# A two-layer sparse graph attention on one core: six gathers of layer 1, in place of ten, ahead of the last store, held behind TensorE's last projection of layer 0, and a fill behind each gather of the last pairs

## The chip, the cores and the metric

The kernel runs on one core of one Trainium2 chip. The metric is the device time of one execution in microseconds (us); for the kernel before, three executions took 172.99, 176.91 and 175.71 us, median 175.71 us. A core has TensorE (PE in the profile; its weight loads are PEld), VectorE (DVE), ScalarE (ACT), GpSimd (POOL) and SyncE (SP), each with an instruction stream of its own, run in order. Streams meet only at semaphores. Plain DMAs are issued by SP here, and indirect DMAs (a gather of rows by a list of indices) by POOL.

## What is computed

`x` is 2048 x 256 in float32, `adj` a 2048 x 2048 matrix of booleans with about two true entries in a column. Both layers do the same with their own weights; only the neighbours of a node enter its softmax.

```python
q = x @ Wq.T
k = x @ Wk.T
v = x @ Wv.T
mask = adj.T
scores = where(mask, q @ k.T, -1e30)
attn = softmax(scores, axis=1)
attn = where(mask, attn, 0.0)
x = layernorm(x + attn @ v)          # twice: layer 0, then layer 1
```

## The kernel before

**Tiles.** A tile `t` is 128 nodes, so there are `T` = 16 tiles, worked on in `PAIRS` = 8 pairs: pair `p` holds tiles 2p and 2p+1. Products with Wq and Wk are folded into one matrix `M` for each layer, so that a score is the product of a row `Q` and the neighbour's own row of x. At the start the kernel packs the adjacency into words, and finds each node's neighbours: the first neighbour of each node in each of two groups of source rows (`d_row[:, t, 0]` from rows below 768, the first three pairs; `d_row[:, t, 1]` from the rest), and a list of all further neighbours of a tile's nodes (`e_row`). These index lists serve both layers.

**Gathers.** For each tile and layer POOL issues three indirect DMAs of 128 rows (128 KB) each: `direct_row(rows, t, 0)` and `direct_row(rows, t, 1)` into `xd` (line 420), and `overflow_row(rows, t)` into `xo` (line 425). Layer 0 gathers from the input `x`, layer 1 from `x1_dram` (`x1_rows` in the profile: `x_rows`), where SP stores the normalised rows of layer 0, one DMA for each of pairs 0 to 6 (line 362) and one for each of tiles 14 and 15 (line 367). 96 gathers in all, 48 in each layer. Behind most of them stands a **fill**: `rest(width)` (line 415), a memset of `width` bfloat16 columns of a scratch tile that nothing reads; `LONG` is 512 and `SHORT` is 320. Each fill waits for the fill before it (`rested`).

**What POOL waits for.** In layer 0, for the index lists. In layer 1, the rows of group 0 lie in pairs 0 to 2 of the layer before, so `direct_row(..., t, 0)` needs only the first three stores (`x1_first`) and, because it writes over `xd[:, t, 0]`, that ScalarE has read layer 0's content of it (`first_in`). The kernel runs the first `AHEAD` = 10 of these ahead of the wait for the last stores (`x1_stored`, line 473); all other gathers of layer 1 stand behind that wait: 16 into `xo`, 16 with k = 1, and the 6 left with k = 0. For each pair they are issued in the order `xo` of both tiles, then the first tile's `xd` (k = 1, then k = 0 where it was not ahead), then the second tile's.

**The other engines.** They walk through the pairs in the same order. For pair p VectorE multiplies `expanded` PSUM with `xo` (`edge_product`, line 887), then `Q` with `xd` (`product`, line 898, waits for `d_in[t][k]`), takes the top of the scores (`tops`, line 926), ScalarE takes exponents (line 571) and scales the first rows (line 579), VectorE adds the second ones (`both`, line 934), TensorE sums the rows over the neighbours (`sums`, lines 1282 and 1284), ScalarE copies the sums out, TensorE projects them with Wv (`projected`, line 1299), VectorE adds the residual (`residual`, line 951) and takes statistics, and ScalarE or VectorE normalises. TensorE also makes the queries of later pairs and of layer 1 between these (`transposes`, line 1151; `queries`, line 1166). Its order in the last pair of a layer is: `tops_of_edges` (7, tile 0), `scatter` (7, tile 1), `projected` (6, 0), `tops_of_edges` (7, tile 1), `sums` (7, 0), `projected` (6, 1), `projected` (7, 0), `sums` (7, 1), `projected` (7, 1). Each `projected` of pairs 6 and 7 raises `o_ready` by one, so `o_ready` is 4 when the last projection of layer 0 is done.

Of the kernel before, what the change touches and what calls it, by code (L numbers as in the profile page):

```python
# [17 lines left out]
T = N // P  # L18
# [22 lines left out]
HT = T // HALVES  # L41
S = 2
# [8 lines left out]
PAIRS = T // 2  # L51
# [3 lines left out]
LONG = 512  # L55
FIRST_PAIRS = 3
FIRST_ROWS = 2 * P * FIRST_PAIRS
AHEAD = 10
EARLY_PAIRS = 2
SHORT = 320  # L60


def edges_and_dense(nc, x, adj, wq, wk, wv, out):

    ctx = ExitStack()
    with ctx:
# [3 lines left out]
        def sem(name):  # L70
            return ctx.enter_context(nc.semaphore(name))
# [62 lines left out]
        def lent(first, width, dt=F32):  # L134

            home = list_room if dt == F32 else list_room.bitcast(dt)
            return home[:, first * HT:(first + width) * HT].rearrange("p (t k) -> p t k", t=HT)
# [4 lines left out]
        first_p, rest, second_p, code1, code2 = (lent(2 * CODES + i * KW, KW) for i in range(4, 9))  # L142
# [44 lines left out]
        s = {n: sem(n) for n in names}  # L187
# [15 lines left out]
        def need(eng, name, value):  # L203
            if not isinstance(value, int) or value > 0:
                eng.wait_ge(s[name] if isinstance(name, str) else name, value)
# [171 lines left out]
        def _(pool):  # L377
# [34 lines left out]
            def rest(width):  # L412

                need(pool, "rested", rests["n"])
                pool.memset(pause[:, 0:width], 0.0).then_inc(s["rested"], 1)  # L415
                rests["n"] += 1

            def direct_row(rows, t, k):

                pool.indirect_dma_start(xd[:, t, k, :], None, rows,  # L420
                                        bass.IndirectOffsetOnAxis(ap=d_row[:, t, k:k + 1], axis=0)).then_inc(d_in[t][k], 16)

            def overflow_row(rows, t):

                pool.indirect_dma_start(xo[:, t, :], None, rows,  # L425
                                        bass.IndirectOffsetOnAxis(ap=e_row[:, t:t + 1], axis=0)).then_inc(o_in[t], 16)

            def direct(rows, t, width=SHORT):

                for k in range(S):  # L430
                    direct_row(rows, t, k)
                    rest(width)

            def overflow(rows, t):

                overflow_row(rows, t)
                rest(SHORT)

            pool.wait_ge(s["directs"], 1)
            for t in range(3):  # L440
                direct(x, t, LONG)
            direct(x, 3)
            pool.wait_ge(s["directs"], 2)
            direct(x, 4)
            direct(x, 5)
            pool.wait_ge(s["listed"], 1)
            for t in range(6):
                overflow(x, t)
# [6 lines left out]
            pool.wait_ge(s["listed"], 2)  # L455
            for t in (HT, HT + 1):
                overflow(x, t)
            for t in range(HT + 2, T - 2):
                overflow(x, t)
                direct(x, t)  # L460
            for t in (T - 2, T - 1):
                overflow_row(x, t)
                for k in range(S):
                    direct_row(x, t, k)
            rest(LONG)


            pool.wait_ge(s["x1_first"], 16 * FIRST_PAIRS)
            for t in range(AHEAD):
                pool.wait_ge(s["first_in"], 2 * (t // 2 + 1))  # L470
                direct_row(x1_dram[0:FIRST_ROWS, :], t, 0)
                rest(SHORT)
            pool.wait_ge(s["x1_stored"], 16 * (PAIRS + 1 - FIRST_PAIRS))
            for k in range(PAIRS):
                paced = 0 < k < PAIRS - 1
                for t in (2 * k, 2 * k + 1):
                    overflow_row(x1_dram, t)
                    if paced:
                        rest(SHORT)
                for t in (2 * k, 2 * k + 1):  # L480
                    direct_row(x1_dram, t, 1)
                    if paced:
                        rest(SHORT)
                    if t >= AHEAD:
                        direct_row(x1_dram, t, 0)
                        if paced:
                            rest(SHORT)

            with too_many(pool):
                pool.memset(no_edge_ident[:, :], 0.0).then_inc(sa["no_edge_set"], 1)  # L490
# [952 lines left out]
```

## Time and profile before

| what | value |
|---|---|
| median of three executions | 175.71 us (172.99 to 176.91) |
| the profiled execution, its own time | 174.37 us |
| its span in the trace | 172.6 us |
| PE busy | 141.9 us, 82% of the span |
| POOL busy | 130.9 us, 76% |
| DVE busy | 121.8 us, 71% |
| ACT busy | 101.6 us, 59% |
| gathers, layer 0 | 32 into xd, 32.7 us; 16 into xo, 15.7 us |
| gathers, layer 1 | 32 into xd, 31.8 us; 16 into xo, 15.2 us |
| fills | 81, 32.2 us |
| chain that ended last, by engine | POOL 31%, PE 26%, SP's DMA queue 9% |
| mean granted clock of TensorE | 0.928 of full |

The span runs from the first to the last instruction that the trace has, and the profiled execution's own time is 1.77 us more. Busy times are sums over instructions; the short dispatch gaps between POOL's instructions are not in them. In a timeline row stand start, duration, engine, line and operation, and in brackets how long the engine stood idle before it and what ended that.

### The profile page before, as it was taken

Reading aid. Unit: us, or ns where it says so; the run is one execution under the profiler, and the core shown is the slowest. Engines: PE = TensorE matmul, PEld = TensorE weight load, DVE = VectorE, ACT = ScalarE, POOL = GpSimd, SP = SyncE. Lnnn points to the kernel's source line nnn. Section 1 sums busy time; section 2 is a strip of 40 time slices with the busy share of each in tenths; the row PEclk is TensorE's granted clock in tenths of the full one; section 3 lists DMA queues with packets and bytes.
Section 4 is the critical chain, followed back from the end, with each engine's and each line's share of the span. In section 5 each row is a group of like instructions: output and inputs, shape, how many; then the busy total and the mean of one; then the engine's idle time right before and its main releaser. Section 6 shows DMA issues by size and latency. Waiting matters only on the chain.

```text
span 172.6 us, 3582 instructions
## 1 busy us (share of the span) xinstructions
PE 141.9 (82%) x1028; PEld 123.0 (71%) x1028; DVE 121.8 (71%) x548; ACT 101.6 (59%) x297; POOL 130.9 (76%) x200
## 2 busy tenths in 40 slices
PE   3678968789999959999698951999998999968820
PEld 0566956679798959988576831899997899957710
DVE  2369869976798795788988814517698797877660
ACT  2003551579577788787786420536679688758450
POOL 7079898889889888887889878899888889760000
PEclk9999985899999999999999998589999999995895
DMA  5999999623223345354445743233335435352032
GB/s 150 291 333 304 309 344 351 184 88 91 77 78 96 113 128 139 89 147 144 113 135 124 235 99 98 90 91 91 95 85 142 143 89 154 102 156 80 2 103 87
DMA packets 21061, 24.90 MB, mean 144 GB/s; under 512 B 2096, under 2 KB 17968, under 8 KB 21040
## 3 DMA queue, kind: packets, MB, share of 16 engines
q0 software_dynamic: 4608, 12.59, 27.0%
q1 hardware_dynamic: 16432, 12.06, 23.5%
q8 instruction: 10, 0.16, 0.4%
q14 instruction: 11, 0.09, 0.1%
HBM read 20.45 MB, written 4.19 MB: 143 GB/s over the span
## 4 chain that ended last, share of the span: by engine, by line
POOL 31%; PE 26%; SPq 9%; issue 8%; DMA 7%; DVE 7%; ACT 6%; POOLq 1%; DVEq 0%; ACTq 0%
POOL xd L420 15%; POOL xo L425 9%; POOL pause L415 8%; SPq L336 7%; PE PS L1166 7%; PE PS L1299 6%; DMA X<-in_x 5%; PE PS L1237 3%; PE PS L1284 3%; DMA xd<-x_rows,d_row 2%; DVE prod L898 2%; ACT first_row L579 2%; PE PS L1258 2%; PE PS L1151 2%; PE PS L1282 1%
## 5 line engine op out<-in xcount | busy, mean ns | idle before, releaser
L420 POOL DMA_INDIRECT xd<-in_x,d_row x32 | 32.7, 1023 | 10.9 <-issue 5.6
L420 POOL DMA_INDIRECT xd<-x_rows,d_row x32 | 31.8, 994 | 6.0 <-issue 5.7
L1166 PE MATMUL PS<-M,xt 128*128 128x256 f32 x128 | 34.9, 421 | 1.7 <-ACT xt L518 1.7
L1299 PE MATMUL PS<-WvT,y_sb 128*128 128x256 f32 x128 | 33.3, 402 | 1.1 <-ACT y_sb L602 0.9
L415 POOL MEMSET pause<- 128x320 bf16 (+1 forms) x81 | 32.2, 398 | 0.0
L898 DVE CUSTOM_DVE_ANT_0 prod<-Q,xd,d_none 128x256 f32<-128x256 f32 x64 | 28.5, 480 | 4.5 <-DMA xd<-x_rows,d_row 3.9
L1166 PEld LDWEIGHTS PS<-M,xt 128*128 128x128 f32 x128 | 25.3, 208 | 5.5 <-ACT xt L518 2.1
L1299 PEld LDWEIGHTS PS<-WvT,y_sb 128*128 128x128 f32 x128 | 23.9, 198 | 4.2 <-ACT y_sb L602 1.3
L1284 PE MATMUL PS<-weight,xo 128*128 128x128 f32 x128 | 23.2, 282 | 0.0
L1284 PEld LDWEIGHTS PS<-weight,xo 128*128 128x128 f32 x128 | 20.3, 200 | 0.5
L1282 PE MATMUL PS<-ident,both_rows 128*128 128x128 f32 x64 | 18.1, 283 | 2.2 <-ACT weight L592 2.1
L934 DVE SCALAR_TENSOR_TENSOR both_rows<-xd,exps,first_row 128x256 f32<-128x256 f32 x32 | 14.5, 485 | 5.9 <-ACT first_row L579 5.7
L527 ACT ACTIVATE Q<-PS 128x512 f32<-128x512 f32 x16 | 9.5, 595 | 14.1 <-PE PS L1166 8.5
L425 POOL DMA_INDIRECT xo<-in_x,e_row x16 | 15.7, 982 | 2.7 <-issue 2.7
L571 ACT ACTIVATE exps<-slots,neg_top 128x11 f32<-128x11 f32 x32 | 9.4, 296 | 13.9 <-DVE neg_top L926 13.2
L425 POOL DMA_INDIRECT xo<-x_rows,e_row x16 | 15.2, 952 | 3.0 <-issue 3.0
L1237 PE MATMUL PS<-Q,own 128*128 128x256 f32 x64 | 16.8, 385 | 0.0
L951 DVE SCALAR_TENSOR_TENSOR X<-PS,inv,X 128x256 f32<-128x256 f32 x32 | 14.3, 477 | 2.9 <-PE PS L1299 2.9
L887 DVE CUSTOM_DVE_ANT_0 prod<-PS,xo 128x256 f32<-128x256 f32 x32 | 13.3, 416 | 3.8 <-DMA xo<-x_rows,e_row 3.5
L1258 PEld LDWEIGHTS PS<-score_k,own_t 128*128 128x128 f32 x64 | 9.7, 199 | 7.9 <-issue 7.4
L579 ACT ACTIVATE first_row<-xd,exps 128x256 f32<-128x256 f32 x32 | 14.7, 502 | 0.6
L629 ACT ACTIVATE X<-X,off_mean,root 128x256 f32<-128x256 f32 x24 | 13.0, 589 | 2.9 <-DVE off_mean L977 2.9
(123 smaller groups left out, 249.4 us busy)
## 6 DMA issues: line engine op xcount, KB each, us to landing
adj_words<-in_adj SPq DMA_DIRECT2D x8, 512.0 KB, 7.1
x_rows<-X SPq DMA_DIRECT2D x7, 256.0 KB, 2.9
out<-X SPq DMA_DIRECT2D x7, 256.0 KB
X<-in_x SPq DMA_DIRECT2D x2, 512.0 KB, 8.9
X<-in_x SPq DMA_DIRECT2D x1, 1024.0 KB, 11.2
W<-in_L_gnn_Wq SPq DMA_DIRECT2D x2, 256.0 KB, 6.2
W<-in_L_gnn_Wk SPq DMA_DIRECT2D x2, 256.0 KB, 5.9
xd<-in_x,d_row POOLq DMA_INDIRECT x32, 3.3
```

What stands on the lines that cost most here:

```text
L415: pool.memset(pause[:, 0:width], 0.0).then_inc(s["rested"], 1)
L420: pool.indirect_dma_start(xd[:, t, k, :], None, rows, bass.IndirectOffsetOnAxis(ap=d_row[:, t, k:k + 1], axis=0)).then_inc(d_in[t][k], 16)
L425: pool.indirect_dma_start(xo[:, t, :], None, rows, bass.IndirectOffsetOnAxis(ap=e_row[:, t:t + 1], axis=0)).then_inc(o_in[t], 16)
L579: act.activation(first_row[:, n % 2, j, :], xd[:, 2 * p + j, 0, :], ACT.Copy, scale=exps[:, n % 2, j, 0:1]).then_inc(s["first_in"], 1)
L898: dve.tensor_tensor_reduce(out=prod[:, S * j + (k + n * (n >= PAIRS)) % S, :], in0=Q[:, t, :], in1=xd[:, t, k, :], op0=ALU.mult, op1=ALU.a ...
L934: dve.scalar_tensor_tensor(out=both_rows[:, n % 2, j, :], in0=xd[:, 2 * p + j, 1, :], scalar=exps[:, n % 2, j, 1:2], in1=first_row[:, n % ...
L951: dve.scalar_tensor_tensor(out=X[layer + 1][:, t, :], in0=projected_into(j), scalar=inv[:, t:t + 1], in1=X[layer][:, t, :], op0=ALU.mult, ...
L1166: last = nc.tensor.matmul(PS[:, queries_into(z), j * D:j * D + D], xt[:, z % 2, j, h, :], M[:, z // PAIRS, h, :], start=(h == 0), stop=(h ...
L1237: last = nc.tensor.matmul(expanded(n, j), own[:, 2 * p + j, :], Q[:, 2 * p + j, :], start=True, stop=True)
L1282: nc.tensor.matmul(y[:, h * P:h * P + P], both_rows[:, n % 2, j, h * P:h * P + P], ident[:, :], is_transpose=True, start=True, stop=False)
L1284: last = nc.tensor.matmul(y[:, h * P:h * P + P], xo[:, t, h * P:h * P + P], weight[:, n % 2, j, :], start=False, stop=True)
L1299: last = nc.tensor.matmul(projected_into(j), y_sb[:, n % 2, j, h, :], WvT[:, layer, h, :], start=(h == 0), stop=(h == H - 1))
```

## The change

Three things, all on POOL. In layer 0 the fills behind the gathers of tiles 3, 4 and 5 (k = 0 and 1) become long ones, and tiles 14 and 15 get a short fill behind each of their gathers, in place of one long fill behind all six. `AHEAD` goes from 10 to 6, and ahead of those six stands a wait for `o_ready` at 4. In layer 1 the gathers of the last pair get fills too (pair 0's first four still have none).

```diff
-AHEAD = 10
+AHEAD = 6
@@
             pool.wait_ge(s["directs"], 1)
-            for t in range(3):
+            for t in range(4):
                 direct(x, t, LONG)
-            direct(x, 3)
             pool.wait_ge(s["directs"], 2)
-            direct(x, 4)
-            direct(x, 5)
+            direct(x, 4, LONG)
+            direct(x, 5, LONG)
@@
-            for t in range(HT + 2, T - 2):
+            for t in range(HT + 2, T):
                 overflow(x, t)
                 direct(x, t)
-            for t in (T - 2, T - 1):
-                overflow_row(x, t)
-                for k in range(S):
-                    direct_row(x, t, k)
-            rest(LONG)
 
 
             pool.wait_ge(s["x1_first"], 16 * FIRST_PAIRS)
+
+            pool.wait_ge(s["o_ready"], 4)
             for t in range(AHEAD):
                 pool.wait_ge(s["first_in"], 2 * (t // 2 + 1))
                 direct_row(x1_dram[0:FIRST_ROWS, :], t, 0)
                 rest(SHORT)
             pool.wait_ge(s["x1_stored"], 16 * (PAIRS + 1 - FIRST_PAIRS))
             for k in range(PAIRS):
-                paced = 0 < k < PAIRS - 1
                 for t in (2 * k, 2 * k + 1):
                     overflow_row(x1_dram, t)
-                    if paced:
+                    if k > 0:
                         rest(SHORT)
                 for t in (2 * k, 2 * k + 1):
                     direct_row(x1_dram, t, 1)
-                    if paced:
+                    if k > 0:
                         rest(SHORT)
                     if t >= AHEAD:
                         direct_row(x1_dram, t, 0)
-                        if paced:
-                            rest(SHORT)
+                        rest(SHORT)
```

POOL's stream where layer 0 ends, from tile 15's gather into `xo` to the first gather of layer 1, before the change (`in_x` is the input, `x1_rows` the rows of layer 0):

```order
L425 DMA xo<-in_x,e_row 128x256
L420 DMA xd<-in_x,d_row 128x256 x2
L415 MEMSET pause 128x512 [waits rested]
L420 DMA xd<-x1_rows,d_row 128x256 [waits first_in,x1_first]
L415 MEMSET pause 128x320 [waits rested]
```

and after it:

```order
L425 DMA xo<-in_x,e_row 128x256
L415 MEMSET pause 128x320 [waits rested]
L420 DMA xd<-in_x,d_row 128x256
L415 MEMSET pause 128x320 [waits rested]
L420 DMA xd<-in_x,d_row 128x256
L415 MEMSET pause 128x320 [waits rested]
L420 DMA xd<-x1_rows,d_row 128x256 [waits first_in,o_ready,x1_first]
```

A fill has come between the gathers, and the first gather of layer 1 has the wait for `o_ready` besides its two others.

POOL's stream at its end, the last fill of pair 6 and the six gathers of pair 7, before the change:

```order
L415 MEMSET pause 128x320 [waits rested]
L425 DMA xo<-x1_rows,e_row 128x256 x2
L420 DMA xd<-x1_rows,d_row 128x256 x4
```

and after it:

```order
L415 MEMSET pause 128x320 [waits rested]
L425 DMA xo<-x1_rows,e_row 128x256
L415 MEMSET pause 128x320 [waits rested]
L425 DMA xo<-x1_rows,e_row 128x256
L415 MEMSET pause 128x320 [waits rested]
L420 DMA xd<-x1_rows,d_row 128x256
L415 MEMSET pause 128x320 [waits rested]
L420 DMA xd<-x1_rows,d_row 128x256
L415 MEMSET pause 128x320 [waits rested]
L420 DMA xd<-x1_rows,d_row 128x256
L415 MEMSET pause 128x320 [waits rested]
L420 DMA xd<-x1_rows,d_row 128x256
```

The six gathers are the same ones; there are now six fills among and behind them. Between the two places, behind the wait for `x1_stored`, POOL issues 42 gathers where it issued 38.

## Rows read from the trace of the kernel before

**Rows 1.** The page: the span, and each engine's busy us, share of the span and instructions.

```profile
span 172.6 us, 3582 instructions
...
PE 141.9 (82%) x1028; PEld 123.0 (71%) x1028; DVE 121.8 (71%) x548; ACT 101.6 (59%) x297; POOL 130.9 (76%) x200
```

**Rows 2.** The chain that ended last: start, duration, what; its last step that is a gather's transfer.

```profile
150.78 3.42 DMA xd<-x_rows,d_row
```

**Rows 3.** VectorE's timeline in layer 1: `both` of pairs 4 and 5, the last wait on a gather.

```profile
138.10 0.89 DVE L934 SCALAR_TENSOR_TENSOR both_rows<-xd,exps,first_row 128x256 f32<-128x256 f32 x2 [0.38 <-ACT first_row L579]
...
144.94 0.89 DVE L934 SCALAR_TENSOR_TENSOR both_rows<-xd,exps,first_row 128x256 f32<-128x256 f32 x2 [0.38 <-ACT first_row L579]
...
156.62 0.48 DVE L898 CUSTOM_DVE_ANT_0 prod<-Q,xd,d_none 128x256 f32<-128x256 f32 x1 [0.48 <-DMA xd<-x_rows,d_row]
```

**Rows 4.** POOL's timeline where fills go from long to short.

```profile
18.06 0.95 POOL L420 DMA_INDIRECT xd<-in_x,d_row  x1 [0.16 <-issue]
...
19.73 0.95 POOL L420 DMA_INDIRECT xd<-in_x,d_row  x1 [0.16 <-issue]
...
21.22 0.95 POOL L420 DMA_INDIRECT xd<-in_x,d_row  x1 [0.16 <-issue]
```

**Rows 5.** POOL's timeline at the end of layer 0: tile 14, tile 15, first gather of layer 1.

```profile
75.93 0.95 POOL L425 DMA_INDIRECT xo<-in_x,e_row  x1 [0.16 <-issue]
77.19 0.94 POOL L420 DMA_INDIRECT xd<-in_x,d_row  x1 [0.30 <-issue]
...
82.20 1.18 POOL L420 DMA_INDIRECT xd<-in_x,d_row  x1 [0.30 <-issue]
...
84.08 1.07 POOL L420 DMA_INDIRECT xd<-x_rows,d_row  x1 [0.16 <-issue]
```

**Rows 6.** The DMAs by line: count, KB each, median us to landing.

```profile
xd<-in_x,d_row POOLq DMA_INDIRECT x32, 3.3
...
x_rows<-X SPq DMA_DIRECT2D x2, 128.0 KB, 3.2
```

**Rows 7.** VectorE's timeline at the end of layer 0: tile 15's product, row sum, last residual.

```profile
85.95 0.48 DVE L898 CUSTOM_DVE_ANT_0 prod<-Q,xd,d_none 128x256 f32<-128x256 f32 x1
...
87.36 0.49 DVE L934 SCALAR_TENSOR_TENSOR both_rows<-xd,exps,first_row 128x256 f32<-128x256 f32 x1 [0.24 <-ACT first_row L579]
...
92.86 0.48 DVE L951 SCALAR_TENSOR_TENSOR X<-PS,inv,X 128x256 f32<-128x256 f32 x1 [0.29 <-PE PS L1299]
```

**Rows 8.** TensorE's timeline: a sum of pair 7 in layer 0, start of layer 1, line 1166 later.

```profile
87.97 0.30 PE L1282 MATMUL PS<-ident,both_rows 128*128 128x128 f32 x1
...
106.55 0.81 PE L1258 MATMUL PS<-score_k,own_t 128*128 128x8 f32 x4 [4.96 <-DVE score_k L907]
...
108.83 3.76 PE L1166 MATMUL PS<-M,xt 128*128 128x256 f32 x8
...
118.14 1.97 PE L1166 MATMUL PS<-M,xt 128*128 128x256 f32 x8
```

**Rows 9.** POOL's timeline in layer 1: first gathers of pairs 0, 1, 7, and the last.

```profile
99.65 0.95 POOL L425 DMA_INDIRECT xo<-x_rows,e_row  x1 [0.16 <-issue]
...
104.66 0.95 POOL L425 DMA_INDIRECT xo<-x_rows,e_row  x1 [0.30 <-issue]
...
146.84 0.95 POOL L425 DMA_INDIRECT xo<-x_rows,e_row  x1 [0.16 <-issue]
...
153.49 0.94 POOL L420 DMA_INDIRECT xd<-x_rows,d_row  x1 [0.30 <-issue]
```

**Rows 10.** SP's queue: the stores of tiles 14 and 15 of layer 0.

```profile
95.19 0.92 SPq L367 DMA_DIRECT2D x_rows<-X  x2
```

**Rows 11.** Stretches: length, busy us (instructions) by engine, TensorE's granted clock, DMA share, GB/s.

```profile
106.00:108.00 2.00, 0.85 (x5) 0.79 (x5) 0.98 (x5) 0.06 (x1) 1.69 (x3) 0.69 0.38 94
108.00:110.00 2.00, 2.00 (x7) 1.82 (x8) 0.90 (x3) 1.94 (x9) 1.84 (x3) 0.50 0.35 113
158.00:160.00 2.00, 2.00 (x9) 1.76 (x8) 1.39 (x5) 1.12 (x4) 0.00 (x0) 0.50 0.07 23
```

## The prediction

> **What bounds the kernel now.** Read the page's first lines first: the span is 172.6 us, TensorE is busy 82% of it and GpSimd 76% [rows 1]. Shares do not name the bound, because GpSimd's dispatch gaps are not counted. So next its timeline: from the first gather to the one at 153.49 us it stands idle for 0.16 us (behind a fill) or 0.30 us (behind a gather) each time, and never longer. No semaphore holds it; not even the wait for the last stores of layer 0 shows, at the first gather behind it [rows 9]. Its rate is therefore the sum of its own instructions. Then the chain of waits: its last transfer is the gather issued at 150.78 us for tile 14, landed after 3.42 us [rows 2], and VectorE then waited 0.48 us for tile 15's [rows 3]. In the middle of layer 1 the other engines need no gather urgently: `both` of two pairs lie 144.94 - 138.10 = 6.84 us apart with no wait on a DMA between [rows 3]. So TensorE, VectorE and ScalarE set the pace of a pair, and GpSimd, without pause, arrives at pair 7 just as late as they do. Two nearly equal bounds: whatever makes the last gather later makes the end later.
>
> **Prices of a gather.** With a short fill, 28 gathers from pair 1 to pair 7 took 146.84 - 104.66 = 42.18 us, 1.506 us each [rows 9]. Without a fill, pair 0's four took 104.66 - 99.65 = 5.01 us, 1.25 us each. With a long fill one takes 19.73 - 18.06 = 1.67 us against 21.22 - 19.73 = 1.49 us with a short one, 0.18 us more [rows 4].
>
> **Part 1, fills in layer 0.** Six fills grow: 6 x 0.18 = 1.1 us. Nothing absorbs this on GpSimd, which never waits, so tile 14's first gather goes from 75.93 to 77.0 us [rows 5]. The gathers of tiles 14 and 15 then come at 1.50 us steps: 77.0 + 5 x 1.50 = 84.5 us for the sixth, which was issued at 82.20 us; 2.3 us later. Its landing is the median 3.3 us behind [rows 6]: 87.8 us in place of 85.5. VectorE used these rows at 85.95 us without a wait [rows 7], so it now waits for them 87.8 - 85.95 = 1.9 us. Pair 6 is not touched: tile 13's last gather stood one step ahead of 75.93, at 74.4, and landed at some 77.7 us, and VectorE used it about one pair (6.84 us) ahead of 85.95, at 79.1, so 1.4 us of slack cover the 1.1. Behind tile 15's product VectorE's stream holds `both` of tile 14 at 87.36 us, which had waited 0.24 us for ScalarE; its move is therefore 1.9 - 0.3 = 1.6 us. TensorE's sums of that tile, at 87.97 us, wait for it [rows 8], and the rest of the layer hangs on those: layer 0 ends **1.6 us later**. The bounds are 0, if landings are at the short end and idle slots take it up, and 2.3, if the whole delay of the sixth gather comes through. I take 1.6, since the chain can be followed row by row.
>
> **Part 2, the wait for `o_ready`.** VectorE was released by TensorE's last projection of layer 0 at 92.86 us [rows 7]; the same count releases GpSimd, now at 92.9 + 1.6 = 94.5 us. GpSimd would be ready at 84.5 + 1.5 = 86.0 us (first gather of layer 1 was at 84.08 us [rows 5]), and so stands idle 8.5 us. Queued behind this wait are all 48 gathers of layer 1. The price: first gather at 94.6 us against 84.08.
>
> **Part 3, six in place of ten.** 6 x 1.50 = 9.0 us, so tile 0's `xo` is issued at 103.6 us, against 99.65 [rows 9]: 4.0 us later. Is the wait for the stores an issue? They were issued by 95.19 + 0.92 = 96.1 us [rows 10] and land after 3.2 us [rows 6], at 99.3, or 1.6 us later with part 1: 100.9, before 103.6. It costs nothing; the wait for `o_ready` covers it. Behind it stand 42 gathers in place of 38. Pair 0's four take 5.0 us as before. The other 38 all have fills, and the last starts 37 x 1.506 = 55.7 us after the first of them: 103.6 + 5.0 + 55.7 = 164.3 us. It was 153.49 us: **10.8 us later**. By cause: 4.0 us from the start, 4 x 1.506 = 6.0 us from four more gathers, and 5 x 1.506 - 6.65 = 0.9 us from five fills among the last six gathers (6.65 is 153.49 - 146.84).
>
> This last price may be set against a rule. The trace has each gather hold GpSimd for 0.95 us [rows 9]. The Trainium skill, page "DMA: Bandwidth & Descriptors", section "Anatomy of one DMA — SWDGE (gpsimd) path", calls descriptor generation "small, variable" and says one can emit many descriptors before it shows. By that rule the four moved gathers would cost next to nothing and the sum would be some 5 us smaller; the trace disagrees, and I go by the trace.
>
> **Part 4, what is late next.** Pairs 3 to 7 now need six gathers each behind the gate, 6 x 1.506 = 9.0 us, against a pair's own 6.8: the others fall in step with GpSimd, 2.2 us idle in each. The last rows land 156.62 - 153.49 = 3.1 us after issue, at 167.4 us. From VectorE's product at 156.62 us to the span's end were 16.0 us. Of these about 0.5 us were not this tile's: TensorE was still on pair 6's projection at half clock. With tile 14's rows 3.0 us ahead of tile 15's (2.7 before), and TensorE waiting, that is done earlier, so I take 15.5 us. End of the span: 167.4 + 15.5 = 182.9 us, **+10.3 us**. The extra fills themselves run on GpSimd alone and end before the last store.
>
> **Sum.** The profiled execution took 174.37 us: 174.37 + 10.3 = 184.7 us. The median of the three runs lay 1.3 us above it, their spread is 3.9 us, so the forecast for a median is **185 us**, 5% slower. About 2% can be told from no change.
>
> **Rivals.**
>
> *A: layer 0 ends when it did.* For it: TensorE has gaps of a few tenths in pair 7 that could take up part of the delay; against: rows 7 and 8 show a chain with 0.3 us of slack. All times are 1.6 us lower: 183.1 by the profile. Chance 0.12.
>
> *B: TensorE loses its clock and becomes the bound.* After its 4.96 us of idleness [rows 8] the granted clock fell, 0.69 and then 0.50 of 2.4 GHz, which is 1.2 GHz, and was so again at 158 us [rows 11]; eight matmuls of line 1166 took 3.76 us in place of 1.97 [rows 8]. A pair of nearly full TensorE work at the half rate takes up to 2 x 6.8 = 13.6 us, more than GpSimd's 9.0. If one late pair runs so, the end is up to 4.5 us later, 189; a second low stretch in the last pair alone costs 1 to 2. For it: 2.2 us idle in every pair, and more at the last gather. Against: the tail before was at 1.2 GHz already, and pairs 3 to 6 have slack to make it good. It decides from the point where TensorE's pair takes more than 9.0 us. Chance 0.12. The Trainium skill, page "TensorE: Matmul & The Clock Gate", section "Part 1: The HAM clock gate", says that the throttled state is the default and activity lifts it; by it the longer idle stretches would favour this rival, and the trace agrees as far as its fall after 4.96 us.
>
> *C: not slower.* If a fill ran beside a gather's descriptor work, each gather would take 1.25 us even with one. Then without part 1's delay the stream starts at 93.0 us, six gathers end at 100.5, and 41 x 1.25 = 51.3 us later the last is issued, at 151.8 us, before the 153.49 of now; 1.7 us earlier: 172.7 us, or up to 175 if the others' own pace holds the end where it was. Over 2% faster would need 1.8 us more, from a tail of layer 0 that runs faster without gathers beside it; the trace has no stretch that shows such a gain. The point from which it decides is 1.29 us for a gather, (153.49 - 100.5)/41. Against: 28 gathers in a row took 1.506 [rows 9]. Chance 0.05, of which 0.02 is over 2% faster.
>
> *D: the new wait does not hold.* If `o_ready` stood at 4 by 86.0 us, the six gathers would be done by 95 and the stores gate at 100.9: all is 103.6 - 100.9 = 2.7 us earlier, 182.0. Against: the count is of TensorE's last four projections, and the last ends near 92.9 us. Chance 0.03.
>
> The forecast itself has 0.68; its own range is 183 to 187, for the landing of a few gathers (1.2 us for one now and then, in place of 0.95) and the spread of the runs. A and D reach down to 182, half of B up to 188.5: range **182 to 188.5**. Faster 0.02, within 2% 0.03, slower 0.95.
>
> **What would show it.** GpSimd idle 8 to 9 us in one piece, ended by TensorE's line 1299, near 94.5 us; 42 gathers from 103 to 164 us at 1.5 us; tile 15's product in layer 0 waiting on a DMA about 1.9 us; VectorE waiting on a DMA in each of pairs 3 to 7 of layer 1, some 2 us a pair; the last product near 167.5 us and about 15.5 us from there to the end. I am wrong if the last gather is issued before 158 us, if GpSimd's steps are not 1.5 us, or if the end is more than 17 us behind the last product.

## The result, and the profile after

| | before | after |
|---|---|---|
| median | 175.71 us (10 executions, 172.99 to 178.91) | 186.27 us (10 executions, 183.92 to 187.66) |
| profiled execution, its own time | 174.37 us | 183.94 us |
| its span | 172.6 us | 182.2 us |

The ratio of after to before is 1.065, with a 95% interval of 1.058 to 1.073. Here and below a ratio leaves out each kernel's slow executions, those more than 1.5% above its fastest, so it is not quite that of the medians (1.060). The forecast was 185 us, in a range from 182 to 188.5.

The page of the changed kernel, its span and busy times, to be set beside [rows 1]:

```profile
span 182.2 us, 3593 instructions
...
PE 146.1 (80%) x1028; PEld 125.2 (69%) x1028; DVE 121.0 (66%) x548; ACT 101.6 (56%) x297; POOL 133.8 (73%) x211
```

VectorE's and ScalarE's busy times are what they were but for 1%, TensorE's is 4.2 us longer with the same 1028 matmuls, GpSimd's 2.9 us longer with eleven more fills, and the span has grown by 9.6 us. So most of the time was added to waits and not to work. GpSimd's timeline of the changed kernel (start, duration, engine, line, operation; in brackets the idle time before it), with layer 0's last gather, layer 1's first, then the first gathers of pairs 0 and 7, and the last:

```profile
83.46 0.95 POOL L420 DMA_INDIRECT xd<-in_x,d_row  x1 [0.16 <-issue]
...
93.61 0.95 POOL L420 DMA_INDIRECT xd<-x_rows,d_row  x1 [8.82 <-issue]
...
102.59 0.95 POOL L425 DMA_INDIRECT xo<-x_rows,e_row  x1 [0.16 <-issue]
```

```profile
155.55 0.95 POOL L425 DMA_INDIRECT xo<-x_rows,e_row  x1 [0.16 <-issue]
...
163.10 0.95 POOL L420 DMA_INDIRECT xd<-x_rows,d_row  x1 [0.16 <-issue]
```

Here the loss enters. Where the kernel before went on after 0.16 us [rows 5], GpSimd stands idle for 8.82 us. Pair 0 starts at 102.59 against 99.65 us, and the last gather stands at 163.10 against 153.49 us [rows 9]: 9.6 us later, as much as the span grew. Then VectorE in layer 1, each row a product that waited on a gather; the last three pairs, two waits each:

```profile
145.22 0.48 DVE L892 CUSTOM_DVE_ANT_0 prod<-Q,xd,d_none 128x256 f32<-128x256 f32 x1 [1.18 <-DMA xd<-x_rows,d_row]
...
148.03 0.48 DVE L892 CUSTOM_DVE_ANT_0 prod<-Q,xd,d_none 128x256 f32<-128x256 f32 x1 [1.21 <-DMA xd<-x_rows,d_row]
...
154.29 0.48 DVE L892 CUSTOM_DVE_ANT_0 prod<-Q,xd,d_none 128x256 f32<-128x256 f32 x1 [1.56 <-DMA xd<-x_rows,d_row]
...
157.13 0.48 DVE L892 CUSTOM_DVE_ANT_0 prod<-Q,xd,d_none 128x256 f32<-128x256 f32 x1 [1.25 <-DMA xd<-x_rows,d_row]
...
163.42 0.49 DVE L892 CUSTOM_DVE_ANT_0 prod<-Q,xd,d_none 128x256 f32<-128x256 f32 x1 [1.46 <-DMA xd<-x_rows,d_row]
...
166.28 0.48 DVE L892 CUSTOM_DVE_ANT_0 prod<-Q,xd,d_none 128x256 f32<-128x256 f32 x1 [1.07 <-DMA xd<-x_rows,d_row]
```

In the kernel before, pairs 4 and 5 lay 6.84 us apart without such a wait [rows 3]. Now the second waits of pairs 5, 6 and 7 stand at 148.03, 157.13 and 166.28 us: 9.1 us a pair, which is GpSimd's six steps. The end of the chain of waits (start, duration, what) says the same; its last transfer is now tile 15's, the very last gather, where it was tile 14's [rows 2]:

```profile
163.10 3.16 DMA xd<-x_rows,d_row
...
166.28 0.48 DVE prod L892
```

The end of layer 0 on VectorE, beside [rows 7]:

```profile
86.35 0.48 DVE L892 CUSTOM_DVE_ANT_0 prod<-Q,xd,d_none 128x256 f32<-128x256 f32 x1 [0.38 <-DMA xd<-in_x,d_row]
...
87.43 0.47 DVE L928 SCALAR_TENSOR_TENSOR both_rows<-xd,exps,first_row 128x256 f32<-128x256 f32 x1
...
92.89 0.48 DVE L945 SCALAR_TENSOR_TENSOR X<-PS,inv,X 128x256 f32<-128x256 f32 x1 [0.29 <-PE PS L1293]
```

The last residual has not moved (92.86 to 92.89 us), though tile 15's product now waits 0.38 us.

TensorE at the start of layer 1, beside [rows 8], and its wait for pair 6's scores; then its granted clock in some stretches (length, busy us by engine, granted clock, DMA share, GB/s), beside [rows 11]:

```profile
109.51 0.99 PE L1252 MATMUL PS<-score_k,own_t 128*128 128x8 f32 x4 [7.89 <-DVE score_k L901]
...
111.98 3.76 PE L1160 MATMUL PS<-M,xt 128*128 128x256 f32 x8
...
156.03 0.58 PE L1252 MATMUL PS<-score_k,own_t 128*128 128x8 f32 x4 [1.77 <-DVE score_k L901]
```

```profile
106.00:108.00 2.00, 0.00 (x0) 0.00 (x0) 0.21 (x3) 0.00 (x0) 1.39 (x3) 0.61 0.25 76
...
112.00:114.00 2.00, 2.00 (x6) 1.64 (x7) 1.23 (x4) 1.70 (x6) 1.77 (x3) 0.50 0.37 98
158.00:160.00 2.00, 1.75 (x7) 1.44 (x5) 1.49 (x10) 1.55 (x7) 1.71 (x3) 0.50 0.57 180
...
166.00:168.00 2.00, 1.51 (x6) 0.98 (x6) 1.68 (x9) 1.82 (x9) 0.00 (x0) 0.97 0.39 131
168.00:170.00 2.00, 1.66 (x7) 1.67 (x8) 1.65 (x7) 0.54 (x2) 0.00 (x0) 0.50 0.00 0
```

The idle stretch ahead of pair 0 is 7.89 us instead of 4.96, and the clock falls to 0.50 (1.2 GHz) behind it as before. It is low again from 158 us to 164 us, behind the 1.77 us in which TensorE waited for pair 6's scores, and once more at 168 us.

### The profile page after: what moved, and what is told of

Read it like the earlier page. It is cut to its first block, busy times and chain, and to the rows that moved or that the text cites. A ratio compares the mean times of both kernels' runs of the same rounds, so it can differ in the third digit from the quotient of the medians.

```text
span 182.2 us, 3593 instructions
## 1 busy us (share of the span) xinstructions
PE 146.1 (80%) x1028; PEld 125.2 (69%) x1028; DVE 121.0 (66%) x548; ACT 101.6 (56%) x297; POOL 133.8 (73%) x211
## 4 chain that ended last, share of the span: by engine, by line
POOL 34%; issue 10%; PE 3%; DMA 2%; DVE 2%; ACT 0%; POOLq 0%
POOL xd L420 16%; POOL pause L415 9%; POOL xo L425 8%; PE PS L1293 2%; DMA xd<-x_rows,d_row 2%; PE PS L1278 1%; DVE X L979 1%; DMA xd<-in_x,d_row 1%; DVE prod L892 0%; PE PS L1276 0%; DVE X L945 0%; DVE bn_pair L952 0%; ACT y_sb L596 0%; PE PS L1263 0%; DVE moment L961 0%
## 5 line engine op out<-in xcount | busy, mean ns | idle before, releaser
L420 POOL DMA_INDIRECT xd<-x_rows,d_row x32 | 30.8, 961 | 14.1 <-issue 14.1
L420 POOL DMA_INDIRECT xd<-in_x,d_row x32 | 31.9, 998 | 10.3 <-DVE d_row L755 5.3
L415 POOL MEMSET pause<- 128x320 bf16 (+1 forms) x92 | 37.3, 406 | 0.1
L1160 PE MATMUL PS<-M,xt 128*128 128x256 f32 x128 | 36.4, 435 | 1.1 <-ACT xt L512 1.1
L1160 PEld LDWEIGHTS PS<-M,xt 128*128 128x128 f32 x128 | 26.3, 216 | 5.2 <-ACT xt L512 1.4
L1278 PE MATMUL PS<-weight,xo 128*128 128x128 f32 x128 | 24.1, 289 | 0.0
L1278 PEld LDWEIGHTS PS<-weight,xo 128*128 128x128 f32 x128 | 21.2, 208 | 0.4
L1276 PE MATMUL PS<-ident,both_rows 128*128 128x128 f32 x64 | 18.7, 293 | 2.9 <-ACT weight L586 2.2
L1252 PE MATMUL PS<-score_k,own_t 128*128 128x8 f32 x64 | 9.5, 253 | 11.4 <-DVE score_k L901 11.4
L521 ACT ACTIVATE Q<-PS 128x512 f32<-128x512 f32 x16 | 9.5, 595 | 15.5 <-PE PS L1160 10.3
```

Source lines behind the costliest of these rows:

```text
L420: pool.indirect_dma_start(xd[:, t, k, :], None, rows, bass.IndirectOffsetOnAxis(ap=d_row[:, t, k:k + 1], axis=0)).then_inc(d_in[t][k], 16)
L1160: last = nc.tensor.matmul(PS[:, queries_into(z), j * D:j * D + D], xt[:, z % 2, j, h, :], M[:, z // PAIRS, h, :], start=(h == 0), stop=(h ...
L1252: last = nc.tensor.matmul(PS[:, 2, j * KO:(j + 1) * KO], own_t[:, 2 * p + j, :], score_k[:, n % 2, j, :], start=True, stop=True)
L1276: nc.tensor.matmul(y[:, h * P:h * P + P], both_rows[:, n % 2, j, h * P:h * P + P], ident[:, :], is_transpose=True, start=True, stop=False)
L1278: last = nc.tensor.matmul(y[:, h * P:h * P + P], xo[:, t, h * P:h * P + P], weight[:, n % 2, j, :], start=False, stop=True)
```

## Experiments

Each kernel has one profiled execution, and was timed against the kernel before. Times of the table (us) come from the profiled executions; the last two columns are worked out from them. Executions of one kernel differ: ahead16's profiled one is the longest of its six (spans 178.6 to 181.7 us), and gate_only's is 2.3 us above the median of its five.

| kernel | first gather of layer 1 | first of pair 0 | last gather | span | span - first of pair 0 | span - last gather |
|---|---|---|---|---|---|---|
| before | 84.08 | 99.65 | 153.49 | 172.6 | 73.0 | 19.1 |
| changed | 93.61 | 102.59 | 163.10 | 182.2 | 79.6 | 19.1 |
| gate_only | 95.34 | 110.34 | 164.06 | 183.6 | 73.3 | 19.5 |
| ahead6_only | 83.28 | 96.93 | 156.24 | 175.1 | 78.2 | 18.9 |
| fills_only | 84.66 | 100.08 | 154.94 | 173.1 | 73.0 | 18.2 |
| after_no_gate | 85.02 | 98.11 | 158.99 | 178.0 | 79.9 | 19.0 |
| after_gate2 | 92.24 | 102.87 | 163.36 | 182.3 | 79.4 | 18.9 |
| after_bare1 | 95.21 | 102.79 | 155.99 | 175.4 | 72.6 | 19.4 |
| before_bare1 | 84.47 | 101.28 | 149.17 | 172.5 | 71.2 | 23.3 |
| no_fills | 79.33 | 98.41 | 145.71 | 170.1 | 71.7 | 24.4 |
| no_fills_ahead6 | 77.74 | 98.16 | 150.59 | 169.9 | 71.7 | 19.3 |
| no_fills_ahead14 | 77.95 | 100.34 | 142.39 | 171.5 | 71.2 | 29.1 |
| ahead16 | 84.26 | 108.78 | 153.78 | 181.7 | 72.9 | 27.9 |

**Two bounds can be read off it,** each from one trace a kernel. No span ends less than 71.2 us behind pair 0's first gather, nor less than 18.2 us behind the last gather, and each is close to one of the two: either 71.2 to 73.3 us behind the first (the chain of TensorE, VectorE and ScalarE through eight pairs), or 18.9 to 19.1 us behind the last (GpSimd's stream). The kernel before has 73.0 and 19.1 and stands on both.

### The wait alone: gate_only

```diff
             pool.wait_ge(s["x1_first"], 16 * FIRST_PAIRS)
+            pool.wait_ge(s["o_ready"], 4)
```

> The kernel before with nothing added but the wait for TensorE's last projection (AHEAD stays 10, fills as before). Theory 1 (the end follows GpSimd's release plus 48 gathers; how many of them stand ahead of the stores does not enter): first gather of layer 1 at 93.6 us instead of 84.1, last at about 93.6 + 69.4 = 163.0, the end 9 to 9.5 us later, ratio about 1.053. Theory 2 (as my sum had it: four gathers moved behind the stores cost 6.0 us of the 10.8): without them only 4 to 5 us later, ratio about 1.025.

Ratio to before 1.057 (1.041 to 1.073), which contains theory 1's 1.053 and not theory 2's 1.025. GpSimd's first gather of layer 1, its first of pair 0 and its last, and VectorE's waits on a gather for pair 0, for pair 1 and, the last there is, for pair 7:

```profile
95.34 0.95 POOL L420 DMA_INDIRECT xd<-x_rows,d_row  x1 [11.15 <-issue]
...
110.34 0.95 POOL L425 DMA_INDIRECT xo<-x_rows,e_row  x1 [0.16 <-issue]
```

```profile
164.06 0.95 POOL L420 DMA_INDIRECT xd<-x_rows,d_row  x1 [0.30 <-issue]
```

```profile
113.38 0.42 DVE L888 CUSTOM_DVE_ANT_0 prod<-PS,xo 128x256 f32<-128x256 f32 x1 [9.80 <-DMA xo<-x_rows,e_row]
...
122.73 0.55 DVE L899 CUSTOM_DVE_ANT_0 prod<-Q,xd,d_none 128x256 f32<-128x256 f32 x1 [1.33 <-DMA xd<-x_rows,d_row]
...
165.29 0.48 DVE L899 CUSTOM_DVE_ANT_0 prod<-Q,xd,d_none 128x256 f32<-128x256 f32 x1 [0.64 <-DMA xd<-x_rows,d_row]
```

Within the intervals, the wait makes the same loss with ten gathers ahead as with six. But not only by the way I expected: from pair 2 to pair 6 no product waits on a DMA, and pair 7's first waits 0.64 us, where the changed kernel waits 1.1 to 1.6 us six times in its last three pairs. Pair 0 starts at 110.34 us, and the others' chain is 73.3 us long from there. So this kernel stands on both bounds, as the kernel before does (73.3 and 19.5 us): with ten gathers between the wait and pair 0 the loss comes through pair 0 and the last gather alike; with six, through the last gather. Some of the delay in this one trace is not the wait's: layer 0's last residual stands at 94.62 us in it, 1.8 us later than before [rows 7].

### Six in place of ten alone: ahead6_only

```diff
-AHEAD = 10
+AHEAD = 6
```

> The kernel before with AHEAD = 6 alone. Theory 1: GpSimd is done with the six at about 93.5 us and then stands idle until the stores have landed, near 99.3 us; behind that 42 gathers, four filled ones more than before, so the last is issued at about 99.3 + 59.5 = 158.8 us and the end is 5.3 us later, ratio 1.03. Theory 2 (the number of gathers ahead does not matter at all): no difference, ratio 1.00.

Ratio 1.033 (1.021 to 1.044), as theory 1 had it. GpSimd's first gather of pair 0 and its last:

```profile
96.93 0.95 POOL L425 DMA_INDIRECT xo<-x_rows,e_row  x1 [4.27 <-DMA x_rows<-X]
```

```profile
156.24 0.95 POOL L420 DMA_INDIRECT xd<-x_rows,d_row  x1 [0.30 <-issue]
```

It waits 4.27 us for the last store, and four gathers that could have filled that time stand behind it. In this execution the stores were issued from 93.93 us and not from 95.19 [rows 10], and landed after 2.3 us and not 3.2 [rows 6], so all of it is earlier than expected; the steps are as expected.

### The fills alone: fills_only

```diff
-AHEAD = 6
+AHEAD = 10
@@
-            pool.wait_ge(s["o_ready"], 4)
```

(against the changed kernel)

> The change without the wait and with AHEAD = 10: only the fills of layer 0's tiles 3, 4, 5, 14, 15 and of layer 1's last pair. Theory 1 (every fill adds to GpSimd's unbroken stream): first gather of layer 1 at 85.0 to 86.0 us, the last at 154.5 to 156, the end 1 to 2.5 us later, ratio 1.005 to 1.015. Rival (a fill costs nothing): last gather at 153.5 or earlier, ratio 1.00 or below.

Ratio 1.028 (1.012 to 1.044). The last gather, at 154.94 us, is 1.5 us later than before, so a fill is not free. The profiled span is only 0.5 us longer, and the timed executions say 1.2 to 4.4%, where I had 0.5 to 1.5%. The direction is shown, the size is not: 1.028 and gate_only's 1.057 would make 1.087 together, and the changed kernel, which also has six ahead, has 1.065.

### The changed kernel without its wait: after_no_gate

```diff
-            pool.wait_ge(s["o_ready"], 4)
```

> The changed kernel without the wait for TensorE's last projection. Theory 1: six gathers end near 94 us, GpSimd waits for the stores until 99.3 us, the last gather is issued near 159.6 us and the end is 6.3 us later than before, 3.3 us earlier than the changed kernel; ratio to before 1.035. Rival (the quiet tail of layer 0 is worth something): layer 0's last projection, 92.9 us in both traces, comes later here than in the changed kernel.

Ratio 1.042 (1.027 to 1.058). GpSimd's first gather of pair 0 is released by the store, and its last follows from there:

```profile
98.11 0.95 POOL L425 DMA_INDIRECT xo<-x_rows,e_row  x1 [4.17 <-DMA x_rows<-X]
```

```profile
158.99 0.95 POOL L420 DMA_INDIRECT xd<-x_rows,d_row  x1 [0.16 <-issue]
```

Span 178.0 us, 4.2 us under the changed kernel (expected 3.3). The rival, that a tail of layer 0 without gathers runs faster, finds nothing worth having: the last residual of layer 0 stands at 93.03 us here and at 92.89 us in the changed kernel, 0.14 us apart.

### A shorter wait: after_gate2

```diff
-            pool.wait_ge(s["o_ready"], 4)
+            pool.wait_ge(s["o_ready"], 2)
```

> The changed kernel with its wait released by the second of TensorE's last four projections of layer 0 (pair 6) and not the fourth. Theory 1: released at about 89.8 us, 3.8 us earlier than in the changed kernel; six gathers end at 98.8, just behind the stores (98.2), so the whole 3.8 us reach the end: last gather near 159.3, span near 178.5, ratio to before 1.04. Rival (the end does not follow the release one for one): less than 2 us off the changed kernel.

Ratio 1.045 (1.037 to 1.053), against 1.065 (1.058 to 1.073): 2.0% of 175.71 us, 3.5 us less, near the expected 3.8. The profiled execution alone would mislead:

```profile
92.24 0.95 POOL L420 DMA_INDIRECT xd<-x_rows,d_row  x1 [7.18 <-issue]
...
102.87 0.95 POOL L425 DMA_INDIRECT xo<-x_rows,e_row  x1 [1.78 <-DMA x_rows<-X]
```

Layer 0 was late in it, with its last residual at 94.71 us, so the release came at 92.24 and not near 89.8, and the store held pair 0 for 1.78 us more.

### No fills in layer 1, in the changed kernel and in the one before: after_bare1, before_bare1

```diff
                 direct_row(x1_dram[0:FIRST_ROWS, :], t, 0)
-                rest(SHORT)
@@
-                    if k > 0:
-                        rest(SHORT)
```

(the same for every `rest` of layer 1; in the kernel before, `paced = False`)

> The changed kernel with every fill of layer 1 taken away (the wait and AHEAD = 6 stay). Theory 1 (GpSimd's step of 1.49 us in layer 1 sets the end of the changed kernel): steps of 1.25 us, first gather at 93.6 us, pair 0's at 101.1, the last at 152.4, 10.7 us earlier than the changed kernel; then the others' own chain sets the end, 57 us from pair 0's first gather to the last product as in the kernel before, so 1.5 us later than before: span near 174, ratio to before 1.01, 8 us less than the changed kernel. Rival (a fill costs GpSimd nothing that counts, and the wait with its 9 us is the whole loss): ratio stays at 1.05 or more.

> The kernel before with every fill of layer 1 taken away. Theory 1: ten gathers end at 96.6 us, the stores have landed at 98.2, so pair 0's gathers start 1.4 us earlier than before; the last gather is issued near 145 us and no product of the last pairs waits on a DMA; the others' chain sets the end, 1 to 1.5 us earlier, ratio 0.99. Rival (the kernel before is bound by the gathers to the end): ratio 0.96 or less. Second rival (gathers without fills get in each other's way): landings over 4 us, and no gain.

after_bare1: ratio 1.007 (0.999 to 1.015). Nothing but memsets that nobody reads was taken out, and all but 0.7% of the loss is gone, with the wait still in its place:

```profile
95.21 0.95 POOL L420 DMA_INDIRECT xd<-x_rows,d_row  x1 [9.82 <-issue]
...
102.79 1.18 POOL L425 DMA_INDIRECT xo<-x_rows,e_row  x1 [0.31 <-issue]
```

```profile
155.99 0.95 POOL L420 DMA_INDIRECT xd<-x_rows,d_row  x1 [0.30 <-issue]
```

The step is (155.99 - 102.79)/41 = 1.30 us, in place of (163.10 - 102.59)/41 = 1.48. GpSimd still stands idle for 9.82 us, which now costs next to nothing: it has slack enough to make it good. VectorE's last wait on a gather is at 108.36 us, in pair 0. This is rival C's case, in a kernel where the step really is 1.25 to 1.3 us.

before_bare1: ratio 1.001 (0.995 to 1.007), no gain, against an expected 0.99. The last gather came 4.3 us earlier, and the time did not follow it, which speaks against the first rival. But pair 0 was released only at 101.28 us, by the store, although the stores were issued from 95.14 us as before [rows 10]:

```profile
101.28 0.94 POOL L425 DMA_INDIRECT xo<-x_rows,e_row  x1 [4.51 <-DMA x_rows<-X]
```

The median landing of the last two stores was 4.6 us here against 3.2 [rows 6]. The fills do not sort these landings: without them they are 4.6, 2.1 (no_fills), 2.1 (no_fills_ahead6) and 2.6 us (no_fills_ahead14), with them 2.3 (ahead6_only) to 4.2 us (ahead16). So the second rival is not borne out, and what made this one late stays open.

### No fills at all: no_fills

```diff
                 for k in range(S):
                     direct_row(rows, t, k)
-                    rest(width)
@@
                 overflow_row(rows, t)
-                rest(SHORT)
```

(and those of layer 1, and the long one at layer 0's end; against the kernel before)

> The kernel before without any fill, in either layer. Theory 1: layer 0's gathers end some 9 us earlier, which nobody waits for; the ten gathers ahead are done long before the stores; the rest as with layer 1's fills alone away, ratio 0.985 to 0.99. Rival (fills in layer 0 keep gathers out of the way of the input loads): layer 0 ends later than 92.9 us and the ratio is 1.00 or more.

Ratio 0.985 (0.979 to 0.992): faster than the kernel before and the changed one, and the lowest ratio here. GpSimd's first gather of pair 0 and its last; then VectorE's last wait on a gather:

```profile
98.41 0.94 POOL L425 DMA_INDIRECT xo<-x_rows,e_row  x1 [6.15 <-DMA x_rows<-X]
```

```profile
145.71 0.94 POOL L420 DMA_INDIRECT xd<-x_rows,d_row  x1 [0.30 <-issue]
```

```profile
103.69 0.48 DVE L894 CUSTOM_DVE_ANT_0 prod<-Q,xd,d_none 128x256 f32<-128x256 f32 x1 [1.80 <-DMA xd<-x_rows,d_row]
```

GpSimd waits 6.15 us for the store: it is ahead everywhere. The stores and the chain of the others now set the end. Layer 0 did end later, its last residual at 93.77 us against 92.86 [rows 7], as the rival said, but the time comes back: pair 0 starts 1.2 us earlier than before and the span is 2.5 us shorter. Taking layer 1's fills out alone gained nothing (before_bare1, 1.001), so the gain came only once layer 0's were gone too. Why is open: in the two traces the difference is in the stores, whose landing released pair 0 at 98.41 us here and at 101.28 us there, though they were issued at 95.67 and 95.14 us.

### Six and fourteen ahead, without fills: no_fills_ahead6, no_fills_ahead14

```diff
-AHEAD = 10
+AHEAD = 6        # no_fills_ahead6
+AHEAD = 14       # no_fills_ahead14
```

> No fill anywhere and AHEAD = 6, no wait for TensorE. Theory 1: pair 0 starts with the landing of the stores (98.4 us) as with ten ahead, the last gather is issued at 98.4 + 41 x 1.26 = 150 us and has landed at 153, at or just ahead of VectorE's last product (about 153.5): no change against the ten, ratio 0.985 to 0.99, so the six in place of ten cost nothing once a gather takes 1.25 us. Rival (the number ahead costs by itself): 3 us more, ratio 1.00 or above.

> No fill anywhere and AHEAD = 14. Theory 1: fourteen gathers end at 97 us, before the stores have landed, so pair 0 starts when it did and nothing else is late: the same as with ten, ratio 0.985. Rival (gathers still bound the end without fills): below 0.975.

no_fills_ahead6: ratio 0.988 (0.978 to 0.998), as expected. The four gathers behind the store that cost 3% with fills cost nothing without:

```profile
98.16 0.94 POOL L425 DMA_INDIRECT xo<-x_rows,e_row  x1 [12.88 <-DMA x_rows<-X]
```

```profile
150.59 0.95 POOL L420 DMA_INDIRECT xd<-x_rows,d_row  x1 [0.30 <-issue]
```

no_fills_ahead14: ratio 1.003 (0.998 to 1.008), where I expected 0.985. That is a miss of 1.8%. Part of it can be seen in the trace: the same four matmuls of pair 6's projection, in the tail of layer 0, in no_fills and then in no_fills_ahead14:

```profile
87.38 1.13 PE L1295 MATMUL PS<-WvT,y_sb 128*128 128x256 f32 x4 [0.17 <-ACT y_sb L601]
```

```profile
87.33 2.00 PE L1295 MATMUL PS<-WvT,y_sb 128*128 128x256 f32 x4 [0.17 <-ACT y_sb L601]
```

They took 2.00 us in place of 1.13: TensorE ran at half its clock there (granted 0.50 from 88 to 90 us, against 1.00 in no_fills), and layer 0's last residual came at 94.99 us, 1.2 us later. Why the clock fell in this stretch, with the same matmuls and the same gaps of TensorE ahead of it, the traces do not say, nor whether four more gathers there make it likelier. The timed executions do not make the clock the cause: its mean was 0.929 to 0.941 over the twelve of this kernel and 0.935 to 0.937 over the six of no_fills. And the kernels' own times, averaged, are 172.5 and 174.1 us, only 1.0% apart; the rest of the 1.8% is in the kernel before, which took 175.0 us beside the one and 173.6 us beside the other. The miss stays open.

### Sixteen ahead: ahead16

```diff
-AHEAD = 10
+AHEAD = 16
```

> The kernel before with AHEAD = 16: all sixteen gathers with k = 0 run ahead of the stores. Theory 1 (two bounds: GpSimd's stream to the last gather, and the others' chain of some 57 us from pair 0's first gather to the last product): GpSimd's stream is as long as before, the last gather at 153 us, but pair 0's first gather is issued at 84.1 + 16 x 1.5 = 108 us, 8.4 us later than before, so the others' chain ends 8 us later with no product of the last pairs waiting on a DMA; ratio 1.045. Rival (only the last gather counts): ratio 1.00.

Ratio 1.048 (1.039 to 1.056), with theory 1. GpSimd's first gather of pair 0, its last, and VectorE's wait for pair 0:

```profile
108.78 0.95 POOL L425 DMA_INDIRECT xo<-x_rows,e_row  x1 [0.16 <-issue]
```

```profile
153.78 0.94 POOL L420 DMA_INDIRECT xd<-x_rows,d_row  x1 [0.30 <-issue]
```

```profile
111.77 0.42 DVE L887 CUSTOM_DVE_ANT_0 prod<-PS,xo 128x256 f32<-128x256 f32 x1 [12.34 <-DMA xo<-x_rows,e_row]
```

The last gather stands where it stood before (153.78 against 153.49 us [rows 9]), and the kernel is 4.8% slower all the same, since pair 0 comes 9.1 us later. This is the other bound by itself. With fills, six ahead is too few and sixteen too many; ten had GpSimd reach pair 0 just behind the landing of the stores.

## Why the prediction was right, point by point

**The bound and the sum.** Right. GpSimd's stream to the last gather set the end: last gather 9.6 us later, span 9.6 us longer. The sum had 10.3 us for the profiled execution; its errors partly cancel (part 1 gave 1.6 us too much, the way to the first gather 0.6 and the tail 0.4 us too little). The median moved by 10.6 us, against a forecast of 185 - 175.71 = 9.3. That the two agree so closely has some luck in it.

**Part 1, fills in layer 0: expected 1.6 us, measured 0.** This step failed, and first at "nothing absorbs this": tile 14's first gather was to go from 75.93 to 77.0 us, and stands at 75.87. That is not the luck of one execution. The five traces with layer 0's fills as before (the kernel before, gate_only, ahead6_only, ahead16, before_bare1) have it at 75.1 to 76.3 us, and the five with the new fills (the changed kernel, fills_only, after_no_gate, after_gate2, after_bare1) at 75.6 to 76.2. Right behind the long fills, at 30 us, the latter are 0.4 us later on average; from 62 us on they are not. What makes up for the long fills the runs do not show. Only the fills among the last six gathers came through: the sixth was issued at 83.46 us, 1.3 us later than before and not 2.3 (1.2 us on average over the five and five). Its rows landed 2.9 us behind that, not the median 3.3. VectorE waited 0.38 us in place of 1.9, and the 0.24 us for which `both` had waited for ScalarE took up most of that. Rival A, for which I had 0.12, is what the trace shows, though for another reason than TensorE's gaps: little of the delay got as far as TensorE.

**Part 2, the wait: first gather expected at 94.6, measured 93.61 us.** Without part 1's delay my own working gives 93.0. The other 0.6 us is the way from TensorE's last projection, whose result released VectorE at 92.89 us, to GpSimd's gather, for which I had put 0.1.

**Part 3, the stream.** Right to a few tenths: six gathers in 102.59 - 93.61 = 9.0 us (9.0), 42 gathers to the last in 163.10 - 102.59 = 60.5 us (60.7). The stores never held it, as forecast. The waits of VectorE came later than I had them, though: not some 2 us in each of pairs 3 to 7, but none in pair 3, 0.75 us in pair 4, and 2.4, 2.8 and 2.5 us in pairs 5, 6 and 7. GpSimd was still ahead of what they needed in pair 3; the sum goes by the last gather and did not rest on these waits.

**Its division by cause was wrong.** I gave 6.0 us to the four gathers moved behind the stores and 4.0 to the start. gate_only moves none and loses as much. The working shows why, had I read it so: behind a wait that holds all of GpSimd's gathers of layer 1, 6 + 42 and 10 + 38 are the same 48. The last gather follows from the first one's start (9.5 us later), not from how the 48 are divided. Six in place of ten costs 3.3% only where GpSimd would otherwise stand idle ahead of the store (ahead6_only), and nothing at 1.25 us a gather (no_fills_ahead6).

**Part 4, the tail: expected 15.5 us, measured 182.2 - 166.28 = 15.9.** The saving did come, and went again: pair 6's projection, at half clock in the kernel before, ran at full clock (its four matmuls before, then in the changed kernel), but the clock was low again at 168 us.

```profile
157.06 2.05 PE L1299 MATMUL PS<-WvT,y_sb 128*128 128x256 f32 x4
```

```profile
166.05 1.13 PE L1293 MATMUL PS<-WvT,y_sb 128*128 128x256 f32 x4 [0.17 <-ACT y_sb L599]
```

Rival B as I priced it did not come: TensorE ran low behind stretches in which it waited, and no pair took longer than GpSimd's nine. The Trainium skill, page "TensorE: Matmul & The Clock Gate", section "Part 1: The HAM clock gate", has activity release the throttle and idleness bring it back; the trace agrees at the idle stretches of 7.89 and 1.77 us: the clock stood at 0.61 from 106 us, before the first had ended, and at 0.50 from 158 us, behind the second. There is also a case here that idleness does not explain: no_fills and no_fills_ahead14 differ in the clock at 88 us with the same TensorE work and gaps ahead of it.

**Rival C** had the direction right and the price somewhat low: with steps of 1.30 us, near its point of 1.29, after_bare1 comes to 1.007, and its profiled execution to 177.1 us, where I had 172.7 to 175. I had priced it by the last gather alone; what holds it is the other bound, pair 0's first gather at 102.79 us. In the changed kernel steps were 1.49 us, so it did not come in. **Rival D** did not come: GpSimd stood idle 8.82 us. after_no_gate shows its price, 4.2 us by the spans (I had 2.7).

**The 1.3 us I left out.** I took the median as a third of a us above the profile's sum; it lies 186.27 - 183.94 = 2.3 us above the profiled execution, as it lay 1.3 above it before. Executions of one kernel differ by 2% (the changed one) to 3.4% (the one before), and the longer ones go with a lower mean clock: 183.92 us at 0.923 and 187.66 us at 0.900 in the changed kernel, 172.01 us at 0.949 and 178.95 us at 0.922 in the kernel before, timed beside gate_only. That this is the cause of the whole spread is not shown.

## What to carry to other kernels

When an engine never waits, add up its steps and ask what else would have to be late before they matter; then find the other bound too, since one knob (here the number of gathers ahead) can trade one for the other, and both must be computed for each setting. A wait put in front of a stream costs its whole idle time if the stream is at the bound, and nearly nothing if it has slack: the wait of some 9 to 11 us cost 5.7% with fills (gate_only) and, together with six ahead, 0.7% without (after_bare1; without the wait it is 0.1%, before_bare1). And work that nobody reads, put in to pace an engine, has to be timed again whenever that engine is near the bound: here taking all of it out was worth 1.5%, and taking out layer 1's alone nothing.

## What the runs showed of the hardware

A gather of 128 rows of 1 KB holds GpSimd for 0.95 us, and the next one starts 1.25 us after it; a memset of 320 columns between them takes 0.38 us, but the gaps around it are shorter, and the step grows by only 0.24 us, to 1.49. I had not expected that a gather's landing would be the same with and without fills: in layer 1 the medians from its start, for `xd` and for `xo`, are 3.1 and 2.9 us in the kernel before, and 3.0 and 2.9 us in no_fills. The Trainium skill, page "DMA: Bandwidth & Descriptors", section "Anatomy of one DMA — SWDGE (gpsimd) path", gives about 2.0 us and the bytes at 436 GB/s, from which I estimate 2.3 us for 128 KB; the traces have some 0.7 us more, counted from the start of GpSimd's instruction.
